# Taking the unread matmuls out from between the first stages' scores

## The chip, the cores and the metric

One Trainium2 chip, all 8 of its cores, one batch element on each. The cores don't talk to each other. The metric is the device time in microseconds of the slowest core.

## The reference

Per batch element, L = 1024 tokens of D = 256, with 16 heads of 16:

```
xn    = (x - mean) * rsqrt(var + eps) * gamma + beta
q,k,v = heads(xn @ W + b);  q, k = rope(q), rope(k)
probs = softmax(causal(q @ k.T / 4))
x     = layernorm(x + x + (probs @ v) @ Wo + bo)
xr,xk = mixes of x with the token before it
x     = layernorm(x + sigmoid(xr @ Wr.T) * (relu(xk @ Wk.T)**2 @ Wv.T))
```

## The kernel before, in words

The attention runs in 12 stages: three stretches of tokens (0 to 511, 512 to 767, 768 to 1023) times four groups of four heads. A stage makes its scores twice.

In the **first pass** (steps `M:n.i`, item i of stage n) TensorE multiplies 48 rows of `q_stack` by `k_stack` (line 1182, float16), adds the causal mask on the diagonal with two more matmuls (line 1190), and VectorE takes each row's maximum out of the bank (line 792). One item fills one of four PSUM banks, so item number m can't start before VectorE has read item m-4. For the first stretch of tokens a stage has 12 items: 2 for the first tile of 128 tokens (2 heads of 128 columns each), 2 for the second tile (2 heads of 256 columns), 4 for the third (one head of 384 columns), 4 for the fourth (512 columns); each head also gets 128 + 64 columns of mask. Heads with an odd number lie in partitions 64 and up, the even ones below, and some neighbouring items are issued in turn (`M:0.2+M:0.3`), so that both halves of the array run at once.

When VectorE has read a stage's last item, GpSimd splits the maxima into two float16 parts (lines 635 to 642), TensorE turns them (step `mturn`, line 1253), ScalarE copies them (line 991), and SyncE's queue writes them by two small DMAs (line 507) under the queries in `q_stack`. In the **second pass** (steps `W:i`, line 1205, 50 rows) the scores come out with the maximum already taken off, and ScalarE makes their exponentials (`probs`, line 968) out of one of three other banks. GpSimd cuts the diagonal (line 608), TensorE multiplies by the values (steps `V`, line 1273). Then follow the output projection and the feed-forward part.

Every engine follows a list of steps that is written out in the code, so no engine can overtake its own list. TensorE's begins

```
M:0.0 M:0.1 M:0.2+M:0.3 M:0.4+M:0.5 M:0.6+M:0.7 M:0.8 M:0.9+M:0.10 M:0.11+M:1.0 M:1.1 M:1.2 M:1.3 mturn:0 M:1.4
M:1.5 M:1.6 M:1.7+M:1.8 M:1.9 M:1.10 M:1.11+M:2.0 M:2.1 W:0 M:2.2+W:1 W:2 W:3 M:2.3 M:2.4+M:2.5 W:4 W:5 mturn:1
```

Ahead of this list stand the projections of q and k and of the values; eight times a value tile is copied out of its bank into `v_padded` by ScalarE (line 921, counted by `s_valuesout`). The list begins when six of the eight copies are made (`SCORED = 6`), the queries and keys have their products, and the first stacks have been loaded.

Between the items of the first pass that stand before `W:0` (26 of them: stages 0 and 1, and `M:2.0` and `M:2.1`) TensorE issues matmuls whose products nobody reads: two per item, of 512 columns, one from partitions 0 to 47 into bank 5 and one from partitions 64 to 111 into bank 6. The function is `keep_awake` (line 1220). Each call first waits for all eight value copies, as both banks have held values. Those into bank 5 are counted in `s_awake`, and `W:0`, the first step of the second pass, waits for them all, for the maxima of stage 0 (`s_mload`), for the rows of ones and for the value copies.

Earlier, before the first x tile arrives, TensorE also turns the identity matrix unread (`unread`, line 1078). These stay as they are.

Of the kernel before, what the change touches and what calls it, by code (L numbers as in the profile page):

```python
# [14 lines left out]
P = 128  # L15
# [4 lines left out]
NT = L // P  # L20
CH = 512
# [18 lines left out]
STACK = SLOTS * DH  # L40
SHIFT = 2

HALF = P // 2
# [16 lines left out]
S1_BANKS, S2_BANKS, ACC, DENSE = (0, 1, 2, 7), (3, 4, 5), 6, 7  # L60
# [90 lines left out]
def second_pass_units(t0, t1):  # L151
# [3 lines left out]
    for j in range(max(t0, t1 - t0)):  # L155
# [17 lines left out]
READ_BY = {"oturn": "onorm", "aturn": "atT", "oproj": "y", "yturn": "y1T", "kproj": "relu", "rproj": "gate",  # L173
           "kv": "ff"}
# [29 lines left out]
STEPS = {}  # L204
# [28 lines left out]

SECOND_PASS = min(i for i, s in enumerate(STEPS["PE"]) if s[0] in ("weights", "pv", *READ_BY))


def program(nc, x, vectors, wq, wk, wv, bo, wo, wr, wkk, wvv, cos, sin, out):
    ctx = ExitStack()  # L240
    with ctx:
        scope = [ctx]

        def sb(name, shape, dt=F32):
            return scope[-1].enter_context(nc.sbuf_tensor(name, shape, dt))
# [4 lines left out]
        def sem(name):  # L250
            return ctx.enter_context(nc.semaphore(name))

        banks = [ctx.enter_context(nc.psum_tensor(f"bank{i}", [P, CH], F32)) for i in range(8)]
# [18 lines left out]
        q_st = sb("q_stack", [P, PAIRS, L], F16)  # L272
        k_st = sb("k_stack", [P, PAIRS, L], F16)
# [89 lines left out]
        s_values, s_valuesout = sem("early_values"), sem("early_values_out")  # L363
# [6 lines left out]
        s2_filled = [sem(f"second_scores{s}") for s in range(N2)]  # L370
        s2_read = [sem(f"weights_made{s}") for s in range(N2)]
        s_highest, s_mhighpart, s_split = sem("highest"), sem("max_high_part"), sem("max_split")
        s_awake = sem("kept_awake")
        s_cut, s_pv = sem("diagonal_cut"), sem("values_summed")
        s_osum, s_orec, s_onorm = sem("sums_out"), sem("sums_reciprocal"), sem("attention_normalised")

# [5 lines left out]
        def probs_of(U):  # L382

            slot = U % RING
            return probs[:, slot] if slot < RING_KEPT else probs_late[:, slot - RING_KEPT]
# [38 lines left out]
        def width(e):  # L424
            return tiles_of(e) * P

        def tiled(buffer, e):

            b, t = FEED_PLACE[e]
            return buffer[:, b, t:t + tiles_of(e)]  # L430

        def turned(buffer, e):

            b, t = FEED_PLACE[e]
            return buffer[:, b, :, t * P:t * P + width(e)]

        with nc.Block() as block:
# [598 lines left out]
            def _(pe):  # L1036
# [65 lines left out]
                for k in range(KC):  # L1102
                    pe.matmul(banks[S2_BANKS[2]][:, 0:D], col[:, BV, k:k + 1].to_broadcast([P, P]), w_sb["o"][:, k, :],
                              start=(k == 0), stop=False)
# [17 lines left out]
                def opened(step):  # L1122

                    slot, use = S1_SLOT[step]
                    if use:
                        pe.wait_ge(s1_read[slot], use)
                    return bank_of(step)
# [6 lines left out]
                def open_scores(step):  # L1134

                    if step[0] == "max":
                        n, i = step[1:]
                        t, half, heads, w, diagonal = ITEMS[n][i]
                        g = STAGES[n][2]
                        for u in range(t // CT + 1):  # L1140
                            if (u, g) not in stacks:
                                stacks.add((u, g))
                                pe.wait_ge(s_stack[u][g], STACKED)
                        if diagonal and not masked:
                            masked.append(True)
                            pe.wait_ge(s_mask, 2)
                            pe.wait_ge(s_maskcopy, 16)
                        slot, use = S1_SLOT[step]
                        if use:
                            pe.wait_ge(s1_read[slot], use)  # L1150
                    else:
                        i = step[1]
                        U, heads = ENTRIES[i]
                        n = UNITS[U][0]
                        if U == FIRST_UNIT[n]:
                            pe.wait_ge(s_mload[n], MLOADED)
                        if step == FIRST_WEIGHTS:
                            pe.wait_ge(s_ones, 32)
                            if awake[0]:
                                pe.wait_ge(s_awake, awake[0])  # L1160

                            pe.wait_ge(s_mul["q"], 4)
                            pe.wait_ge(s_valuesout, NT)
                        slot, use = S2_SLOT[step]
                        if use:
                            pe.wait_ge(s2_read[slot], use)
# [44 lines left out]
                def scores(step, k):  # L1211
                    (first_scores if step[0] == "max" else second_scores)(step, k)

                awake = [0]

                def keep_awake():
                    pe.wait_ge(s_valuesout, NT)

                    for base, bank in ((0, S2_BANKS[2]), (HALF, ACC)):
                        ins = pe.matmul(banks[bank][:, :], q_st[base:base + STACK, 0, 0:P], k_st[base:base + STACK, 0, 0:CH],  # L1220
                                        start=True, stop=True, skip_group_check=True)
                        if bank != ACC:
                            ins.then_inc(s_awake, 1)
                            awake[0] += 1

                begun = set()

                for step in STEPS["PE"]:
                    kind = step[0]
                    if kind in ("max", "weights"):  # L1230
                        if step in begun:
                            continue

                        also = PARTNER.get(step)
                        open_scores(step)
                        for k in range(max(matmuls(step), matmuls(also) if also else 0)):
                            if k < matmuls(step):
                                scores(step, k)
                            if also and k == 0:
                                begun.add(also)  # L1240
                                open_scores(also)
                            if also and k < matmuls(also):
                                scores(also, k)
                        if max(STEPS["PE"].index(s) for s in (step, also or step)) < SECOND_PASS and kind == "max":
                            for _ in range(2 if also else 1):
                                keep_awake()
                    elif kind == "mturn":
                        n = step[1]
                        slot, use = S1_SLOT[step]
# [2 lines left out]
                        for t in range(STAGES[n][1] - STAGES[n][0]):  # L1252
                            ins = pe.transpose(banks[S1_BANKS[slot]][0:MROWS, t * P // 2:(t + 1) * P // 2].bitcast(F16),  # L1253
                                               mparts[:, t * MROWS:(t + 1) * MROWS], ident16[:, :])
                        ins.then_inc(s1_filled[slot], 1)
                    elif kind == "pv":
# [15 lines left out]
                        for h in range(HG):  # L1272
                            ins = pe.matmul(banks[ACC][VW * h:VW * (h + 1), o + part * w:o + (part + 1) * w],  # L1273
                                            v_pad[:, j, g * HG + h, :], probs_of(U)[:, h, part * w:(part + 1) * w],
                                            start=first, stop=U == LAST_UNIT[n], skip_group_check=True)
                        ins.then_inc(s_pv, 1)
                    elif kind == "oturn":
                        n = step[1]
                        pe.wait_ge(s_osum, n + 1)
                        bank = opened(step)  # L1280
                        for t in range(STAGES[n][1] - STAGES[n][0]):
                            ins = pe.transpose(bank[:, t * P:(t + 1) * P], osum[:, n % 2, t * P:(t + 1) * P], ident[:, :])  # L1282
                        ins.then_inc(fill_done(step), 1)
                    elif kind == "aturn":
# [5 lines left out]
                        bank = opened(step)  # L1290
                        for k in range(KC):
                            for t in range(tiles_of(e)):
                                at = k * width(e) + t * P
                                ins = pe.transpose(bank[:, at:at + P], oattn[:, FEED[e][0] + t, k * P:(k + 1) * P], ident[:, :])  # L1294
# [5 lines left out]
                    elif kind == "yturn":  # L1300
                        e = step[1]
                        pe.wait_ge(s_y1[e], 1)
                        bank = opened(step)
                        for k in range(KC):
                            for t in range(tiles_of(e)):
                                at = k * width(e) + t * P
                                ins = pe.transpose(bank[:, at:at + P], tiled(y1, e)[:, t, k * P:(k + 1) * P], ident[:, :])
                        ins.then_inc(fill_done(step), 1)
                    elif kind == "kproj":
# [3 lines left out]
                        bank = opened(step)  # L1313
                        for m in range(KC):
                            for k in range(KC):
                                ins = pe.matmul(bank[:, m * width(e):(m + 1) * width(e)], w_sb["kk"][:, k, m * P:(m + 1) * P],  # L1316
                                                turned(xk, e)[:, k, :], start=(k == 0), stop=(k == KC - 1))
# [53 lines left out]
```

## Time and profile before

| | us |
|---|---|
| median of 3 runs | 184.43 (183.11, 184.43, 186.42) |
| time of the profiled execution | 183.22 |
| its span on the slowest core (5) | 181.5 |
| spans of the eight cores | 180.6 to 181.5 |
| busy on core 5: TensorE, VectorE, ScalarE, GpSimd | 168.9, 147.2, 119.4, 67.0 |

The profiled execution's time is 1.7 us more than the span, which runs from the first to the last instruction of a core, and 1.2 us less than the median.

### The profile page before, as it was taken

How to read it: one execution, taken by the hardware profiler on the slowest of the kernel's cores; microseconds unless marked ns; L12 is line 12 of the kernel's file. 1: busy time of each engine (PE TensorE's matmuls, PEld its weight loads, DVE VectorE, ACT ScalarE, POOL GpSimd, SP SyncE). 2: the span in 40 equal slices, each digit the busy share in tenths (PEclk: the TensorE clock that was granted, in tenths of full speed). 3: DMA queues.
4: the chain of work that ended last, by engine and by line, in shares of the span. 5: the costliest groups of instructions: out<-in, count | busy, mean ns of one | idle time of the engine just before them, and what ended most of it. 6: DMA issues, size and time to landing. Idle time of an engine off the chain costs nothing.

```text
span 181.5 us, 4858 instructions; the slowest of 8 cores (180.6 to 181.5 us)
## 1 busy us (share of the span) xinstructions
PE 168.9 (93%) x1734; PEld 104.7 (58%) x1734; DVE 147.2 (81%) x321; ACT 119.4 (66%) x256; POOL 67.0 (37%) x147
## 2 busy tenths in 40 slices
PE   6979999988999999999999999999899999989970
PEld 6954547855555554545555564655566675548850
DVE  0647999779999999999999999999988302557892
ACT  3074772610195998987898877999885988942420
POOL 3426500541034369587255123324405407203031
PEclk9999999999999999999999999999999999999996
DMA  5798336799285000000000000000000010100012
GB/s 142 207 309 209 109 126 151 192 273 215 75 165 126 6 5 3 5 0 5 6 2 5 0 5 0 0 5 5 1 0 5 1 58 5 58 4 0 2 42 74
DMA packets 12030, 11.79 MB, mean 65 GB/s; under 512 B 1285, under 2 KB 11494, under 8 KB 12006
## 3 DMA queue, kind: packets, MB, share of 16 engines
q1 hardware_dynamic: 12006, 11.48, 23.9%
q8 instruction: 14, 0.23, 0.6%
q14 instruction: 10, 0.08, 0.2%
HBM read 7.09 MB, written 4.19 MB: 62 GB/s over the span
## 4 chain that ended last, share of the span: by engine, by line
PE 36%; DVE 10%; POOL 2%; issue 2%; ACT 1%; POOLq 0%; DVEq 0%; ACTq 0%
PE bank L1060 11%; PE bank L1273 9%; DVE mx L792 7%; PE bank L1205 4%; PE bank L1316 4%; PE bank L1182 4%; PE bank L1282 1%; PE bank L1294 1%; POOL z L646 1%; PE bank L1253 1%; PE bank L1190 1%; DVE stats L675 1%; DVE z L865 1%; ACT zo L894 0%; DVE mhigh L803 0%
## 5 line engine op out<-in xcount | busy, mean ns | idle before, releaser
L792 DVE TENSOR_REDUCE mx<-bank 128x1 f32<-128x512 f32 (+3 forms) x160 | 89.6, 626 | 3.2 <-PE bank L1190 2.3
L968 ACT ACTIVATE probs<-bank 128x512 f32<-128x512 f32 (+2 forms) x108 | 52.2, 546 | 12.2 <-PE bank L1205 10.6
L1182 PE MATMUL bank<-k_stack,q_stack 48*128 48x512 f16 (+3 forms) x192 | 42.5, 327 | 1.4 <-DVE mx L792 1.2
L1205 PE MATMUL bank<-q_stack,k_stack 50*128 50x256 f16 (+3 forms) x288 | 37.5, 272 | 0.3 <-ACT probs L968 0.2
L968 ACT ACTIVATE probs_late<-bank 128x512 f32<-128x512 f32 (+2 forms) x52 | 26.9, 576 | 3.7 <-PE bank L1205 3.6
L1273 PE MATMUL bank<-probs,v_padded 128*32 128x256 f32 (+2 forms) x432 | 27.6, 360 | 0.0
L1182 PEld LDWEIGHTS bank<-k_stack,q_stack 48*128 48x128 f16 x192 | 13.1, 93 | 17.8 <-issue 11.7
L608 POOL TENSOR_SCALAR_AFFINE_SELECT probs<-probs 128x512 f32<-128x512 f32 x21 | 13.3, 636 | 26.1 <-ACT probs L968 26.1
L1205 PEld LDWEIGHTS bank<-q_stack,k_stack 50*128 50x128 f16 x288 | 15.6, 94 | 9.9 <-issue 6.8
L1190 PE MATMUL bank<-mask 64*128 64x128 f16 (+2 forms) x192 | 20.9, 216 | 0.0
L1273 PEld LDWEIGHTS bank<-probs,v_padded 128*32 128x32 f32 x432 | 10.7, 108 | 9.2 <-issue 5.7
L1190 PEld LDWEIGHTS bank<-mask 64*128 64x128 f16 x192 | 13.4, 95 | 3.1
L1273 PE MATMUL bank<-probs_late,v_padded 128*32 128x256 f32 (+2 forms) x208 | 14.3, 374 | 0.1
L535 POOL TENSOR_SCALAR vare<-mv 128x2 f32<-128x2 f32 (+2 forms) x12 | 2.4, 202 | 30.2 <-DVE mv L680 30.1
L1220 PE MATMUL bank<-k_stack,q_stack 48*128 48x512 f16 x52 | 10.5, 377 | 0.5 <-ACT v_padded L921 0.5
L991 ACT ACTIVATE mturn<-bank 8x256 f16<-8x256 f16 (+1 forms) x12 | 5.2, 435 | 8.8 <-PE bank L1253 8.8
L608 POOL TENSOR_SCALAR_AFFINE_SELECT probs_late<-probs_late 128x512 f32<-128x512 f32 x11 | 7.0, 637 | 10.0 <-ACT probs_late L968 10.0
L1078 PE MATMUL bank<-ident 128*128 128x128 f32 x50 | 8.8, 356 | 1.6 <-POOL ident L562 1.6
L1078 PEld LDWEIGHTS bank<-ident 128*128 128x128 f32 x50 | 8.4, 192 | 1.6 <-POOL ident L562 1.6
L865 DVE SCALAR_TENSOR_TENSOR z<-r_sb,bank 128x512 f32<-128x512 f32 (+1 forms) x5 | 2.9, 580 | 7.5 <-PE bank L1060 7.4
L538 POOL TENSOR_TENSOR rdev<-vare,exponent 128x2 f32<-128x2 f32 (+2 forms) x12 | 8.5, 710 | 1.0
L1052 PE MATMUL bank<-xnT,w_k 128*128 128x512 f32 x16 | 7.6, 608 | 1.3 <-ACT xnT L887 1.3
(127 smaller groups left out, 262.1 us busy)
## 6 DMA issues: line engine op xcount, KB each, us to landing
k_stack<-k_parts SPq DMA_DIRECT2D x16, 96.0 KB, 3.6
q_stack<-q_parts SPq DMA_DIRECT2D x16, 96.0 KB, 3.7
k_parts<-parts_k SPq DMA_DIRECT2D x4, 256.0 KB, 3.2
q_parts<-parts_q SPq DMA_DIRECT2D x4, 256.0 KB, 4.1
out<-zo SPq DMA_DIRECT2D x3, 256.0 KB, 2.6
x_sb<-in_x SPq DMA_DIRECT2D x2, 256.0 KB, 2.8
x_sb<-in_x SPq DMA_DIRECT2D x1, 512.0 KB, 7.7
cos_sb<-in_cos SPq DMA_DIRECT2D x2, 256.0 KB, 6.5
```

What stands on the lines that cost most here:

```text
L538: pool.tensor_tensor(rdev[:, n, 0:tiles], vare[:, n, 0:tiles], exponent[:, 0:tiles], ALU.pow)\
L608: pool.affine_select(out=tile, in_=tile, compare_op=ALU.is_ge, fill=0.0, base=0, pattern=[[0, HG], [1, P]], channel_multiplier=-1).then_in ...
L792: dve.tensor_reduce(mx[:, n % 2, half, at:at + tiles * (number - 1) + 1:tiles], bank[:, 0:number * w].rearrange("p (h w) -> p h w", h=numb ...
L968: act.activation(probs_of(U)[:, heads[0]:heads[-1] + 1:2, 0:w], banks[S2_BANKS[slot]][:, 0:w * len(heads)] .rearrange("p (h t) -> p h t", ...
L1052: ins = pe.matmul(bank[:, :], w_sb[n][:, k, c * P:(c + 1) * P], xnT[:, u, k, :], start=(k == 0), stop=(k == KC - 1))
L1060: ins = pe.matmul(bank[:, t * D:(t + 1) * D], src[:, k, t * P:(t + 1) * P], w_sb[w][:, k, :], start=(k == 0), stop=(k == KC - 1))
L1078: pe.transpose(banks[S2_BANKS[2]][:, 0:P], ident[:, :], ident[:, :])
L1182: ins = pe.matmul(banks[S1_BANKS[slot]][:, k * w:(k + 1) * w], q_st[base:base + STACK, pair, t * P:(t + 1) * P], k_st[base:base + STACK, p ...
L1190: ins = pe.matmul(area[:, :, w - P + j * HALF:w], mask[base:base + HALF, 0, j, :], mask[base:base + HALF, 1, j, j * HALF:].unsqueeze(1) .t ...
L1205: ins = pe.matmul(banks[S2_BANKS[slot]][:, k * w:(k + 1) * w], k_st[base:base + STACK + SHIFT, pair, j * P:(j + 1) * P], q_st[base:base + ...
L1220: ins = pe.matmul(banks[bank][:, :], q_st[base:base + STACK, 0, 0:P], k_st[base:base + STACK, 0, 0:CH], start=True, stop=True, skip_group_ ...
L1273: ins = pe.matmul(banks[ACC][VW * h:VW * (h + 1), o + part * w:o + (part + 1) * w], v_pad[:, j, g * HG + h, :], probs_of(U)[:, h, part * w ...
```

## The change

`keep_awake`, its 52 matmuls, the wait for all value copies at the head of each call, and the semaphore `s_awake` with `W:0`'s wait for it are taken out. Nothing is moved, and nothing takes their place.

```
-SECOND_PASS = min(i for i, s in enumerate(STEPS["PE"]) if s[0] in ("weights", "pv", *READ_BY))
...
-        s_awake = sem("kept_awake")
...
                         if step == FIRST_WEIGHTS:
                             pe.wait_ge(s_ones, 32)
-                            if awake[0]:
-                                pe.wait_ge(s_awake, awake[0])
-
                             pe.wait_ge(s_mul["q"], 4)
                             pe.wait_ge(s_valuesout, NT)
...
-                awake = [0]
-
-                def keep_awake():
-                    pe.wait_ge(s_valuesout, NT)
-
-                    for base, bank in ((0, S2_BANKS[2]), (HALF, ACC)):
-                        ins = pe.matmul(banks[bank][:, :], q_st[base:base + STACK, 0, 0:P], k_st[base:base + STACK, 0, 0:CH],
-                                        start=True, stop=True, skip_group_check=True)
-                        if bank != ACC:
-                            ins.then_inc(s_awake, 1)
-                            awake[0] += 1
-
                 begun = set()
...
                             if also and k < matmuls(also):
                                 scores(also, k)
-                        if max(STEPS["PE"].index(s) for s in (step, also or step)) < SECOND_PASS and kind == "max":
-                            for _ in range(2 if also else 1):
-                                keep_awake()
```

## Rows read from the trace of the kernel before

**Rows 1.** The page: span, busy times, busy tenths in 40 slices, the chain's shares.

```profile
span 181.5 us, 4858 instructions; the slowest of 8 cores (180.6 to 181.5 us)
PE 168.9 (93%) x1734; PEld 104.7 (58%) x1734; DVE 147.2 (81%) x321; ACT 119.4 (66%) x256; POOL 67.0 (37%) x147
PE   6979999988999999999999999999899999989970
DVE  0647999779999999999999999999988302557892
PEclk9999999999999999999999999999999999999996
...
PE 36%; DVE 10%; POOL 2%; issue 2%; ACT 1%; POOLq 0%; DVEq 0%; ACTq 0%
```

**Rows 2.** Timeline of VectorE, core 5: start, duration, instruction, [idle before <- releaser].

```profile
36.48 0.43 DVE L792 TENSOR_REDUCE mx<-bank 128x2 f32<-128x256 f32 x1 [1.15 <-PE bank L1190]
37.69 13.59 DVE L792 TENSOR_REDUCE mx<-bank 128x2 f32<-128x256 f32 x26 [0.78 <-PE bank L1190]
51.62 8.67 DVE L792 TENSOR_REDUCE mx<-bank 128x2 f32<-128x512 f32 x17 [0.34 <-PE bank L1190]
```

**Rows 3.** Stretches, core 5: length, busy by engine, clock, DMA share, GB/s.

```profile
60.00:70.00 10.00, 10.00 (x140) 5.21 (x136) 9.96 (x20) 9.52 (x22) 6.18 (x11) 1.00 0.02 4
80.00:90.00 10.00, 9.84 (x144) 5.32 (x145) 9.93 (x23) 8.32 (x19) 5.24 (x10) 1.00 0.02 5
145.00:155.00 10.00, 10.00 (x84) 6.79 (x84) 1.87 (x6) 8.81 (x19) 3.75 (x7) 1.00 0.09 29
```

**Rows 4.** Timeline of TensorE and ScalarE around the first items, core 5.

```profile
35.99 0.28 PE L1182 MATMUL bank<-k_stack,q_stack 48*128 48x128 f16 x2
36.98 0.39 PE L1220 MATMUL bank<-k_stack,q_stack 48*128 48x512 f16 x2 [0.54 <-ACT v_padded L921]
36.55 0.37 ACT L921 ACTIVATE v_padded<-bank 128x256 f32<-128x256 f32 x1
```

**Rows 5.** The unread matmuls on core 5, and their busy time from 37 to 51 us.

```profile
L1220 PE MATMUL bank<-k_stack,q_stack x52: 373/376/387, 37.0 to 49.2; 48*128 48x512 f16 x52
37.00:51.00 14.00, 10.49 (x52) 1.00 0.74 178
```

**Rows 6.** Timeline of VectorE on core 0, core 6 and core 7, in this order.

```profile
37.45 13.60 DVE L792 TENSOR_REDUCE mx<-bank 128x2 f32<-128x256 f32 x26 [0.28 <-PE bank L1190]
...
37.05 13.94 DVE L792 TENSOR_REDUCE mx<-bank 128x2 f32<-128x256 f32 x27 [2.01 <-PE bank L1190]
...
37.53 13.59 DVE L792 TENSOR_REDUCE mx<-bank 128x2 f32<-128x256 f32 x26 [0.35 <-PE bank L1190]
```

**Rows 7.** Spans and mean clocks of the cores.

```profile
core 0: 181.4 us, clock 0.992
...
core 5: 181.5 us, clock 0.991
core 6: 181.3 us, clock 0.991
core 7: 181.5 us, clock 0.998
```

**Rows 8.** Timeline around the first step of the second pass, core 5, all engines.

```profile
45.93 1.32 SPq L507 DMA_DIRECT2D q_stack<-mturn  x2
47.30 0.45 SPq L467 DMA_DIRECT2D k_stack<-k_parts  x1
49.18 0.38 PE L1220 MATMUL bank<-k_stack,q_stack 48*128 48x512 f16 x1
49.64 0.09 PEld L1205 LDWEIGHTS bank<-q_stack,k_stack 50*128 50x128 f16 x1 [0.41 <-issue]
50.08 2.83 ACT L968 ACTIVATE probs<-bank 128x512 f32<-128x512 f32 x6 [4.17 <-PE bank L1205]
50.82 0.37 PE L1205 MATMUL bank<-q_stack,k_stack 50*128 50x512 f16 x1 [0.17 <-ACT probs L968]
52.52 0.43 SPq L467 DMA_DIRECT2D q_stack<-q_parts  x1
```

**Rows 9.** DMA issues of the whole span: size, median us from issue to landing.

```profile
k_stack<-k_parts SPq DMA_DIRECT2D x16, 96.0 KB, 3.6
mask<-mask SPq DMA_DIRECT2D x1, 64.0 KB, 2.0
```

**Rows 10.** TensorE alone by stretches: core 5 to 163 us, then core 0, then core 7.

```profile
50.00:52.00 2.00, 1.83 (x21) 1.00 0.70 90
52.00:54.00 2.00, 1.95 (x25) 1.00 0.92 231
...
161.00:162.00 1.00, 0.61 (x6) 1.00 0.00 0
162.00:163.00 1.00, 0.76 (x5) 1.00 0.00 0
...
10.00:11.00 1.00, 0.32 (x3) 1.00 1.04 340
11.00:12.00 1.00, 0.00 (x0) 1.00 1.09 319
...
180.00:181.00 1.00, 0.00 (x0) 0.91 0.24 82
```

**Rows 11.** Every engine at the end of core 5, by single microseconds.

```profile
175.00:176.00 1.00, 0.96 (x5) 0.50 (x3) 0.96 (x5) 0.38 (x1) 0.00 (x0) 1.00 0.00 0
178.00:179.00 1.00, 0.00 (x0) 0.00 (x0) 0.29 (x1) 0.00 (x0) 0.54 (x1) 0.66 0.21 72
```

## The prediction, made before the result was known

> **What bounds the kernel now.** I read the page first [rows 1]. TensorE is busy 93% of the span and has 36% of it in the chain of waits against VectorE's 10%, so a reader may think that 52 matmuls fewer must make it faster. The slices say where to look instead: the unread matmuls lie between 37 and 49 us [rows 5], and there the busy tenths of VectorE are 7 to 9. The timeline of VectorE [rows 2] settles it. From 37.69 us it takes 26 maxima in 13.59 us with no idle time between them. It was let go late twice only: 0.78 us before that run and 0.34 us after it, both times by the mask matmul that ends an item. From 51.62 us on it runs without a gap again, and the stretches show it at 9.9 of 10 us at 60 and at 80 us [rows 3]; near the end it has less to do (1.87 us in the ten from 145) and TensorE, with 10.00, is the bound. So in the stretch of the change the bound is VectorE, and what TensorE does there counts only where VectorE waits for it. Every later engine hangs on that chain: maxima, their turn, the load, the second pass. A start that is earlier by a while can therefore be carried to the end, since no engine but SyncE's queue works by anything else than these.
>
> **The unread matmuls themselves.** They take 10.49 us of TensorE's time as the profile counts it [rows 5]. Beside VectorE's unbroken run they are worth nothing: TensorE would wait there for a bank instead. The cover is VectorE's 13.59 us [rows 2]. What can be won is in the three places where VectorE, or a wait of TensorE, hangs on them.
>
> **The wait inside them, at the start.** M:0.0 starts at 35.99. The first call of `keep_awake` then waits for all eight value copies, the last of which runs from 36.55 for 0.37 us, and the unread matmul starts at 36.98 [rows 4]; queued behind it are M:0.1 and all that follows. Without it M:0.1 follows M:0.0 at once, some 0.2 us later; its bank is free and its stack is the one that M:0.0 used. VectorE, done with M:0.0 at 36.48 + 0.43 = 36.91, finds it ready. The gain is the gap, 0.78 us [rows 2]. But this is core 5. On the cores whose first item itself came late, the copies were already there: the gap is 0.28 us on core 0, 0.35 on core 7, and on core 6 there is none, its 27 maxima being one run [rows 6]. The other five have 0.78. Since the slowest core counts, this matters more than the size on core 5.
>
> **The wait of W:0 for them.** The last unread matmul starts at 49.18 and takes 0.38, to 49.56, and W:0's weights load at 49.64 [rows 8]. Without the wait, W:0 can follow M:2.1 at about 49.2, some 0.4 us earlier, if the maxima have landed. Their two DMAs were issued from 45.93, the second ending its issue 1.32 us later [rows 8], and no landing is shown for them. I bound it by other DMAs: the mask's 64 KB took 2.0 us, the stacks' 96 KB 3.6 [rows 9]. The second of the two starts at about 46.6, so they land between 48.6 and 50.2; the latter can't be, as W:0 began at 49.64. For 4 KB the lower end is the nearer row, so I take it: the maxima wait for TensorE. The gain is then up to 0.4 us in W:0 and in the first exponential (50.08). M:2.3 stands in the list behind W:3, and W:3 was held by the exponentials until 50.82 [rows 8]; that is where VectorE's second gap, 0.34 us, comes from. With the exponentials 0.4 us earlier against VectorE's chain it closes. Between 0 and 0.34 us; I take 0.34, on every core.
>
> **The sum.** By core: 181.5 - 0.78 - 0.34 = 180.4 on core 5, 181.4 - 0.28 - 0.34 = 180.8 on core 0, 181.5 - 0.35 - 0.34 = 180.8 on core 7, and 181.3 - 0 - 0.34 = 181.0 on core 6, which becomes the slowest [rows 6, 7]. The span falls from 181.5 to 181.0, by 0.5 us; the profiled time from 183.22 to 182.7. The median lies 1.2 us above the profiled time, so I forecast **183.9 us** for it. The bounds of this case are -0.2 (the second gap stays) and -1.1 (an execution in which no core's first item is late). Nothing is queued behind anything new: the change adds no wait, and SyncE's queue has the same steps.
>
> **What the unread matmuls may do besides: the clock.** At the granted clock of 1.00 TensorE is at the upper of its two levels (2.4 GHz), and it is there in every slice but the last. Without them, stage 0's scores and masks are: tile 1, 4 heads of 128 + 192 columns; tile 2, 4 of 256 + 192; tile 3, 4 of 384 + 192; tile 4, 4 of 512 + 192; together 8192 columns. At 2.4 GHz this is 3.4 us of streaming, if no two halves overlapped, beside 12 of 26 of 13.59 us = 6.3 us of maxima [rows 2]. TensorE would be streaming about half of the time, in pieces, with pauses well below a microsecond. Do rows show that it keeps its level so? For: the 0.61 and 0.76 us of work in single microseconds at 161 and 162 us were at 1.00, and so was core 0 with 0.32 us and then nothing from 10 to 12 us [rows 10]. On core 5 the last matmul is over just before 176 us and the clock falls within 178 to 179 us [rows 11]; on core 7 it is still 0.91 in the microsecond from 180 [rows 10]. So it takes an idle time of over 2 us to fall, and the change makes none. Against: in those stretches the work was float32 on 128 rows; nowhere does the trace show 48-row matmuls alone, at half density, for 13 us.
>
> The Trainium skill speaks against the change here: TensorE: Matmul & The Clock Gate, in the section "A second HAM failure mode: psum-queue depth-cycling", tells of a kernel that cycled through PSUM banks with 512-column matmuls and idled so often for short times that its clock went to and fro between the levels. This is what the first pass would look like after the change. By that rule the time would be the first rival's below; by the rows above it is the forecast. The trace of before can't decide, since its unread matmuls fill these pauses.
>
> **First rival, slower: the clock falls in the first pass.** At 1.2 GHz the 8192 columns of a stage take 6.8 us without overlap, against 6.3 of maxima; with the items that run in both halves at once it is less. So a stage loses 0 to 0.5 us, the 2.2 stages 0 to 1.1. The larger price is paid where the second pass begins: from 50 us TensorE is busy 1.83 and then 1.95 of 2 us [rows 10], so every microsecond at half clock there costs up to half a microsecond. I have no row of a rise; the only row of a change of level is the fall, over 2 and in one core over 4 us behind the last matmul. If the rise takes as long, 1.1 to 2.2 us are lost. Together 1.1 to 3.3 us, middle 2.2; less the 0.5 gained, 1.7: **186.1 us**. It decides against the change from 1 us at the lower level in the second pass on the slowest core. It would be slower by more than 2% (3.7 us) only if the level stayed low for some 8 us there, or fell again and again.
>
> **Second rival, the lead is lost.** Later work is bound by something that doesn't come earlier: SyncE's queue issues the late stacks back to back, or the slowest core is one that won nothing in both places. For it: from 47.30 to 52.95 its queue issues one after the other [rows 8]. Against: that queue begins behind the loads of the maxima, which themselves come earlier, and the maxima that need it come long after. The time is **184.4 us**.
>
> **Third rival, more than the sum:** TensorE's queue, freed, feeds VectorE better at other places, and no core's first item is late: -1.1 us or a little more, **183.2 us**. In rows 2 there are no more gaps to close, so this is the top.
>
> **How the numbers follow.** Chances: the forecast, with a gain of 0.2 to 0.9 us, 0.50; the lead lost 0.15; more than the sum 0.10; the clock rival 0.25. Three runs of the same kernel lay 3.3 us apart, so I widen the range by about 0.8 us below the third rival, to 182.4, and take in the first rival's 186.1 with some of that scatter, to 186.7. A measurement of this kernel tells about 2% from no change, which is 3.7 us, and every case's centre lies within: faster by over 2% needs what no row shows, 0.03; slower by over 2% is the far end of the clock rival, 0.09; within 2% 0.88.
>
> **What would show each step.** VectorE's timeline: no 0.78 us behind the first maximum on core 5 (right), or a gap there that another row releases (wrong). The run of maxima goes on over 51.3 without 0.34. W:0's weight load comes right behind M:2.1, within 0.1 us of its mask matmuls; if it still has idle time put down to issue, the landing was the bound. The granted clock in 36 to 60 us: 1.00 throughout is the forecast, anything less the first rival, and then 128x512 matmuls that take clearly longer than 376 ns. The prediction is wrong if the clock is down past 55 us, or if the slowest core's gain is over 1.1 us.

## The result, and the profile after

The changed kernel took 185.52 us (median of 20 runs), the kernel before 184.59 us (20 runs beside them); the ratio is 1.0067, 95% interval [1.0038, 1.0096]. So it is slower, by 1.2 us, where 183.9 and a small gain were forecast. Within 2% it is, as said; the direction is wrong. In some executions two or more cores ran disturbed, at a mean clock below 0.93; such executions, and those over 1.5% above the fastest of the same kernel, are left out of every ratio (the medians are of all), and disturbed cores of every reading.

The page of the changed kernel, to be read against [rows 1]. TensorE has 52 matmuls fewer and is busy for longer, 171.7 us and not 168.9; and the clock has a hole in slices 10 to 13, which is about 41 to 60 us.

```profile
span 183.8 us, 4754 instructions; the slowest of 8 cores (181.4 to 183.8 us)
PE 171.7 (93%) x1682; PEld 103.9 (57%) x1682; DVE 147.2 (80%) x321; ACT 119.7 (65%) x256; POOL 67.1 (37%) x147
PEclk9999999995556999999999999999999999999997
```

The stretches of core 0 (length, busy time of TensorE, weight loads, VectorE, ScalarE, GpSimd, then the granted clock): before the fall TensorE was shown busy for 1.6 to 1.7 of 2 us. Then the clock went to the lower level (0.50, 1.2 GHz) and stayed there through stretches in which TensorE is shown busy without a break.

```profile
36.00:38.00 2.00, 1.70 (x23) 0.78 (x16) 1.74 (x4) 0.71 (x2) 2.00 (x2) 1.00 1.07 274
38.00:40.00 2.00, 1.61 (x15) 0.72 (x14) 2.00 (x6) 0.00 (x0) 0.26 (x1) 1.00 0.82 225
40.00:42.00 2.00, 1.63 (x15) 0.75 (x13) 2.00 (x5) 0.00 (x0) 0.00 (x0) 0.83 1.12 297
48.00:50.00 2.00, 2.00 (x16) 1.09 (x15) 2.00 (x5) 1.09 (x2) 0.63 (x3) 0.50 0.78 153
56.00:58.00 2.00, 2.00 (x25) 1.18 (x28) 1.26 (x3) 0.60 (x1) 0.00 (x0) 0.50 0.57 139
58.00:60.00 2.00, 1.92 (x36) 1.08 (x25) 1.29 (x4) 0.67 (x2) 1.36 (x4) 0.91 0.02 4
```

All eight cores fell, between 38.9 and 41.4 us, and came back between 54.3 and 58.4 us: two of them after 13.7 us, six after 17.1 us. The longest idle time of TensorE on core 0 from 33 us to the fall at 41.3 us is 0.30 us:

```profile
40.81 0.21 PE L1177 MATMUL bank<-k_stack,q_stack 48*128 48x128 f16 x1 [0.30 <-DVE mx L790]
```

The scores at the lower level, in TensorE's groups from 42 to 54 us: a matmul of 512 columns now takes 611 ns; in [rows 5] the same shape took 376. (The changed kernel's file is shorter: its lines 1177, 1185, 790 and 1253 are lines 1182, 1190, 792 and 1273 of the kernel before.)

```profile
L1177 PE MATMUL bank<-k_stack,q_stack 48*128 48x512 f16 x6 | 2.7, 611 | 0.1
```

VectorE on core 0, which answers to [rows 2]. Both gaps of before are gone. M:0.1 now follows M:0.0 at once, so no gap comes behind the first maximum. Five new gaps stand in their place, each ended by a matmul of TensorE.

```profile
36.26 8.06 DVE L790 TENSOR_REDUCE mx<-bank 128x2 f32<-128x256 f32 x16 [1.15 <-PE bank L1185]
44.80 5.60 DVE L790 TENSOR_REDUCE mx<-bank 128x1 f32<-128x384 f32 x11 [0.48 <-PE bank L1185]
50.94 1.62 DVE L790 TENSOR_REDUCE mx<-bank 128x2 f32<-128x512 f32 x3 [0.55 <-PE bank L1185]
53.17 2.30 DVE L790 TENSOR_REDUCE mx<-bank 128x1 f32<-128x384 f32 x4 [0.61 <-PE bank L1185]
56.74 1.62 DVE L790 TENSOR_REDUCE mx<-bank 128x1 f32<-128x512 f32 x3 [1.27 <-PE bank L1185]
59.07 1.02 DVE L790 TENSOR_REDUCE mx<-bank 128x2 f32<-128x256 f32 x2 [0.71 <-PE bank L1185]
```

The gap of 1.27 us lies behind TensorE's first values step, 16 matmuls that at the lower level take 1.93 us; before, the same 16 took 1.07.

```profile
54.07 1.93 PE L1253 MATMUL bank<-probs,v_padded 128*32 128x256 f32 x16
```

**One measure for all that follows.** A core's span less the start of its first maximum leaves out how late its inputs came. Before it is 181.5 - 36.48 = 145.0 us on core 5 and 144.2 to 145.1 on the eight cores [rows 2, 6, 7]; in the changed kernel it is 183.8 - 36.26 = 147.5 on core 0, its slowest, and 145.9 to 147.5 on all.

```profile
core 0: 183.8 us, clock 0.947
core 1: 181.4 us, clock 0.960
```

### The profile page after: what moved, and what is told of

Read it like the earlier page. It is cut to its first block, busy times and chain, and to the rows that moved or that the text cites. A ratio compares the mean times of both kernels' runs of the same rounds, so it can differ in the third digit from the quotient of the medians.

```text
span 183.8 us, 4754 instructions; the slowest of 8 cores (181.4 to 183.8 us)
## 1 busy us (share of the span) xinstructions
PE 171.7 (93%) x1682; PEld 103.9 (57%) x1682; DVE 147.2 (80%) x321; ACT 119.7 (65%) x256; POOL 67.1 (37%) x147
## 4 chain that ended last, share of the span: by engine, by line
PE 36%; DVE 10%; POOL 2%; issue 2%; ACT 1%; POOLq 0%; DVEq 0%; ACTq 0%
PE bank L1058 11%; PE bank L1253 9%; DVE mx L790 7%; PE bank L1200 4%; PE bank L1296 4%; PE bank L1177 4%; PE bank L1262 1%; PE bank L1274 1%; POOL z L644 1%; PE bank L1233 1%; PE bank L1185 1%; DVE stats L673 1%; DVE z L863 1%; ACT zo L892 0%; DVE mhigh L801 0%
## 5 line engine op out<-in xcount | busy, mean ns | idle before, releaser
L1177 PE MATMUL bank<-k_stack,q_stack 48*128 48x512 f16 (+3 forms) x192 | 45.0, 353 | 1.9 <-DVE mx L790 1.2
L1200 PE MATMUL bank<-q_stack,k_stack 50*128 50x256 f16 (+3 forms) x288 | 38.8, 279 | 0.0
L1253 PE MATMUL bank<-probs,v_padded 128*32 128x256 f32 (+2 forms) x432 | 29.1, 376 | 0.0
L1177 PEld LDWEIGHTS bank<-k_stack,q_stack 48*128 48x128 f16 x192 | 13.1, 97 | 20.5 <-issue 12.4
L1185 PE MATMUL bank<-mask 64*128 64x128 f16 (+2 forms) x192 | 22.9, 239 | 0.0
L1185 PEld LDWEIGHTS bank<-mask 64*128 64x128 f16 x192 | 14.2, 105 | 4.6 <-issue 1.9
L673 DVE BATCH_NORM_STATS2 stats<-x_sb 128x6 f32<-128x256 f32 x8 | 2.8, 415 | 7.7 <-DMA x_sb<-in_x 7.7
```

Of the source, the lines that this page charges most:

```text
L1177: ins = pe.matmul(banks[S1_BANKS[slot]][:, k * w:(k + 1) * w], q_st[base:base + STACK, pair, t * P:(t + 1) * P], k_st[base:base + STACK, p ...
L1185: ins = pe.matmul(area[:, :, w - P + j * HALF:w], mask[base:base + HALF, 0, j, :], mask[base:base + HALF, 1, j, j * HALF:].unsqueeze(1) .t ...
L1200: ins = pe.matmul(banks[S2_BANKS[slot]][:, k * w:(k + 1) * w], k_st[base:base + STACK + SHIFT, pair, j * P:(j + 1) * P], q_st[base:base + ...
```

## The experiments

**Theory A** is the clock: the unread matmuls held TensorE's level, and their absence costs more than their waits did. **Theory B** is its rival without a clock: the waits paced the start, and an earlier M:0.1 and W:0 collide with loads or with ScalarE's list.

### The unread matmuls without their waits

```
-                            if awake[0]:                      (at W:0)
-                                pe.wait_ge(s_awake, awake[0])
...
+                        if (slot, use) == (2, 0) and awake[0]:   (W:2)
+                            pe.wait_ge(s_awake, awake[0])
...
-                        if max(...) < SECOND_PASS and kind == "max":
+                        if max(...) < SECOND_PASS and kind == "max" and step not in (('max', 0, 0), ('max', 0, 1), ('max', 0, 2)):
```

(`M:0.2` and `M:0.3` are issued together, so four items are spared.)

> Keeps the unread matmuls but takes away both places where something waits for them: none behind the first four items of stage 0, and the wait for their products stands at W:2 (the first to write that bank) and no longer at W:0. Theory A, the clock: the changed kernel lost its time only because the granted clock fell to 0.50 at 39 to 41 us and came back at 54 to 58. Then the clock is 1.00 here from 36 to 60 us on every core, VectorE's idle times of 0.78 and 0.34 us are gone, and the time is 0.2 to 1.1 us under before (ratio 0.994 to 0.999). Theory B, the waits paced the start: the earlier M:0.1 and W:0 collide with loads or with ScalarE's list, whatever the clock. Then this kernel is slower than before by about as much as the changed one, ratio 1.004 or more, with the clock at 1.00.

Measured: 183.52 us, ratio 0.9943 [0.9899, 0.9987]; and 0.9900 [0.9852, 0.9948] when it was measured again on another chip. VectorE's timeline on core 0 has 48 maxima without a gap from 35.72 us on:

```profile
35.72 24.74 DVE L792 TENSOR_REDUCE mx<-bank 128x2 f32<-128x256 f32 x48 [1.16 <-PE bank L1189]
```

The clock was 1.00 from 36 to 60 us on all cores. Span less first maximum is 143.4 to 143.5 on all eight, 1.6 us under before's core 5. Theory B is out: the same two waits are gone as in the changed kernel, and the kernel is faster. Against this kernel, the changed one lost 2.5 to 4.1 us per core.

Its cores, though, are not alike. In the profiled execution seven of them end by 180.1 us, and one at 181.6:

```profile
core 3: 180.1 us, clock 0.993
...
core 6: 181.6 us, clock 0.986
```

### The two waits one at a time

The first edit alone (the four items), and the second alone (the wait moved to W:2).

> Before, with the unread matmuls behind the first four items of stage 0 left out and W:0's wait as it was. It measures the first term of the forecast by itself. From the first maximum to the end of the core, before took 145.0 us on cores with the 0.78 us gap. Expected: no gap there, the 0.34 us gap at 51 us still there, 144.2 us.

> Before, with the wait for the unread products moved from W:0 to W:2 and nothing else. It measures the second term. Expected: the 0.78 us gap is there, the 0.34 us gap is gone; from the first maximum to the end 144.7 us. The kernel with both changes took 143.4 to 143.5 and not the 143.9 that the two terms make, so one of the two should give about 0.5 us more than its gap.

Each of the two was executed once, so only the cores' traces are read here and not the times. VectorE on core 2 of the first, span 180.2, and on core 5 of the second, span 180.3:

```profile
36.38 13.70 DVE L792 TENSOR_REDUCE mx<-bank 128x2 f32<-128x256 f32 x27 [1.15 <-PE bank L1190]
50.42 9.87 DVE L792 TENSOR_REDUCE mx<-bank 128x2 f32<-128x512 f32 x19 [0.34 <-PE bank L1190]
```

```profile
35.73 0.42 DVE L792 TENSOR_REDUCE mx<-bank 128x2 f32<-128x256 f32 x1 [1.16 <-PE bank L1189]
36.93 23.43 DVE L792 TENSOR_REDUCE mx<-bank 128x2 f32<-128x256 f32 x45 [0.78 <-PE bank L1189]
```

Each closes its own gap and leaves the other. The first is worth 145.0 - (180.2 - 36.38) = 1.2 us, and not 0.78; the second 145.0 - (180.3 - 35.73) = 0.4 to 0.5 us, for a gap of 0.34. Both together gave 1.6 us, which is about their sum. Most of what the first gives beyond its gap is in the idle times that the timeline merges: the first 27 maxima without the wait took 13.70 us from end to end, and on core 6 of before, which had no gap either, 13.94 [rows 6]. On core 6 the unread matmuls still stood before M:0.2, and the third maximum came 0.22 us late.

### Where the lower level costs

Two kernels on the base of the one without waits. In the first the unread matmuls stand only in stage 0 (`and step[1] == 0`), in the second only from stage 1 on (`step[1] >= 1`).

> As the kernel without waits, but unread matmuls in stage 0 alone (eight items of it). Theory A: the clock holds to about 43 us, falls some microseconds later (44 to 49), and the second pass begins at 0.50, as in the changed kernel; VectorE's gaps are those behind 50 us (about 0.6 and 1.3 us), not the earlier 0.5 us ones; ratio to before 1.000 to 1.007. Theory B: same as without waits.

> Unread matmuls only from stage 1 on, and the wait for them at W:2. Theory A: the clock falls at 39 to 41 us as in the changed kernel. If the unread matmuls can also lift it, it is back before the second pass begins near 50 us, VectorE loses only about 0.5 us, and the ratio is 0.996 to 1.001: most of the changed kernel's loss was made in the second pass. If they can only hold it, it stays at 0.50 to 54 to 58 us and the ratio is 1.004 to 1.010. Theory B: ratio 1.004 or more either way.

Stage 0 alone: 184.58 us, ratio 1.0016 [0.9985, 1.0048]. The clock fell at 43.5 to 46.3 us and returned at 53.8 to 57.2; the measure is 145.7 to 146.9. Stage 1 alone: 184.28 us, ratio 1.0009 [0.9968, 1.0051]. The clock fell at 39.6 to 41.8 as in the changed kernel, but returned at 46.4 to 48.6 on six cores and at 50.4 on two; the measure is 145.2 to 145.7 on the six and 146.3 and 146.4 on the two. TensorE on core 0 of the latter (length, busy time, clock), and VectorE there:

```profile
42.00:44.00 2.00, 2.00 (x16) 0.50 0.67 156
46.00:48.00 2.00, 2.00 (x22) 0.60 0.24 70
48.00:50.00 2.00, 2.00 (x30) 1.00 0.69 155
```

```profile
44.89 1.04 DVE L792 TENSOR_REDUCE mx<-bank 128x1 f32<-128x384 f32 x2 [0.84 <-PE bank L1189]
46.22 0.56 DVE L792 TENSOR_REDUCE mx<-bank 128x1 f32<-128x384 f32 x1 [0.29 <-PE bank L1189]
47.19 13.46 DVE L792 TENSOR_REDUCE mx<-bank 128x1 f32<-128x384 f32 x26 [0.41 <-PE bank L1189]
```

So the unread matmuls can lift the level as well as hold it: with them it came back at 46.4 to 50.4 us, and in the changed kernel at 54.3 at the earliest. The same VectorE gaps come back wherever the level is low. On core 0 of the kernel with stage 0 only, the last of the three beyond 49 us is shorter than the changed kernel's, as its clock was back at 55:

```profile
50.08 1.62 DVE L792 TENSOR_REDUCE mx<-bank 128x2 f32<-128x512 f32 x3 [0.55 <-PE bank L1189]
52.31 2.30 DVE L792 TENSOR_REDUCE mx<-bank 128x1 f32<-128x384 f32 x4 [0.60 <-PE bank L1189]
55.56 4.54 DVE L792 TENSOR_REDUCE mx<-bank 128x1 f32<-128x512 f32 x9 [0.95 <-PE bank L1189]
```

Both are near before's time although they have shed both waits (1.6 us). Against the kernel without waits, the low level of 7 us in the kernel with stage 1 costs 1.7 to 2.3 us on six cores, where about 0.5 was expected; the one of 10 us in the kernel with stage 0, which reaches from the first pass into the second, costs 2.3 to 3.0 us on seven. The two prices can't be added up to the changed kernel's. The changed kernel's first pass has nothing unread to do at the lower level and shows one gap of 0.48 us ahead of W:0 on core 0, where the kernel with stage 1 shows 0.84, 0.29 and 0.41. The greater part of the changed kernel's loss therefore lies in the second pass. Neither ratio's interval excludes 1, so the sizes rest on the cores' spans.

### How much of it is needed

One unread matmul per item and not two: `for base, bank in ((0, S2_BANKS[2]),)`.

> As the kernel without waits, but one unread matmul per item (partitions 0 to 47, into bank 5) and not two. Theory A, if how long TensorE streams is what keeps the level: it holds at 1.00 and the ratio is 0.994 to 0.999. If it wants more of the array at work (both halves at once): it falls within the first pass as in the changed kernel, ratio 1.003 to 1.010. Theory B makes no difference between this and the kernel without waits.

Neither side of this expectation held, as both happened. The six executions took 188.8 to 190.9 us beside a before of 184.75. In each, some cores kept the clock and others lost it. The profiled one:

```profile
core 1: 187.5 us, clock 0.939
core 2: 187.3 us, clock 0.937
...
core 5: 184.4 us, clock 0.952
core 6: 179.9 us, clock 0.998
```

Cores that kept it are as good as without waits (core 6: 143.6). Those that lost it had it back only after 17 to 20.5 us and needed 149.1 to 150.7, which is 3 us more than the changed kernel. So an unread matmul is free at the upper level and not at the lower, where TensorE is what VectorE waits for. One per item is worse than none.

The same number of columns, but over all 128 partitions, a product of the mask (mostly zeros) with itself:

```
-  pe.matmul(banks[bank][:, :], q_st[base:base + STACK, 0, 0:P], k_st[base:base + STACK, 0, 0:CH],
+  pe.matmul(banks[bank][:, :], mask[:, 0, 0, :], mask[:, :, :, :].rearrange("p a b c -> p (a b c)"),
```

> One unread matmul of 512 columns per item as in the kernel with one per item, but over all 128 partitions (the mask, mostly zeros) and not over 48. If how much of the array works counts for the level, and not only how long it streams, the clock holds at 1.00 on all cores here, where the kernel with 48 rows lost it on six of eight; spans as without waits (179 to 180 where the start is not late), ratio 0.992 to 0.998. If only the time of streaming counts, it falls here on most cores too, with spans of 184 to 187.

In the profiled execution the clock held through this stretch on all eight cores, where 48 rows lost it on six. The time was not that of the kernel without waits: ratio 1.0110 [0.9997, 1.0224], and 145.9 to 146.2 on the cores. VectorE on core 3:

```profile
36.25 8.31 DVE L792 TENSOR_REDUCE mx<-bank 128x2 f32<-128x256 f32 x16 [1.16 <-PE bank L1189]
51.29 0.69 DVE L792 TENSOR_REDUCE mx<-bank 128x2 f32<-128x512 f32 x1 [0.59 <-PE bank L1189]
52.44 7.74 DVE L792 TENSOR_REDUCE mx<-bank 128x2 f32<-128x512 f32 x15 [0.46 <-PE bank L1189]
```

My reading, which wasn't tried apart, is that a matmul on 128 rows leaves no half of the array for the scores beside it, and that this makes the gaps.

Both halves, 256 columns each:

> The kernel without waits with both unread matmuls per item, each of 256 columns and not 512: as many columns in all as in the kernel with one per item, but in both halves of the array at once. If it is work in both halves that holds the level, it holds on all cores (spans 179 to 182); if it is the total, some cores fall and others don't, as with one per item, and those that fall end at 184 to 188.

In the profiled execution three of eight cores lost the clock between 41 and 49 us, for 3.4 to 6.8 us, and paid about 0.6 us for it (143.9 to 144.1); the others were at 143.4 to 143.6. That execution is among the best. In 8 of the 11, one to three cores have a mean clock of 0.945 to 0.954 and a span of 182.2 to 184.1 us, much like the cores of the changed kernel. The ratio, 0.9965 [0.9918, 1.0012], leaves out most of these; the median of all 11 is 185.12 us beside 184.53 for before. With the same columns in all, one per item took 189.27, so the total of the columns alone doesn't tell; but this version doesn't hold the clock reliably either.

### A second place where the clock is lost

The late core 6 of the kernel without waits had lost its clock at 12.6 us, long before the place of the change: TensorE idled there for 1.57 us, and its projections ran at the lower level, 4 matmuls in 3.59 us against 1.96 on core 5. Its first maximum came at 38.16 us and not at 35.6 to 36.6. The length of the idle time doesn't decide it by itself: on core 3 of the same execution it was 1.86 us and the clock stayed, and in the kernel with the first wait gone core 6 lost it with 1.33 us. (Timeline of TensorE, cores 5, 6 and 3.)

```profile
11.52 1.96 PE L1052 MATMUL bank<-xnT,w_k 128*128 128x512 f32 x4 [1.53 <-ACT xnT L887]
...
12.38 3.59 PE L1052 MATMUL bank<-xnT,w_k 128*128 128x512 f32 x4 [1.57 <-ACT xnT L887]
...
12.51 1.96 PE L1052 MATMUL bank<-xnT,w_k 128*128 128x512 f32 x4 [1.86 <-ACT xnT L887]
```

The edit, on top of the kernel without waits: `WARM_TURNED` from 2 to 10, eight more unread transposes ahead of that gap.

> The kernel without waits and eight more unread transposes of the identity ahead of the first projection (ten and not two), where TensorE idles 0.7 to 1.6 us; the one core of the profile of the kernel without waits that lost the clock at 12.5 us ended 1.5 us after the others. If idle time there is the cause, no core falls at 12 to 16 us, and the time is 0.5 to 1.5 us under the kernel without waits: ratio to before 0.986 to 0.992. If the extra transposes delay the projection instead, the first maximum comes later on all cores and the ratio is 0.995 or more.

> The same with eight more early unread transposes: no core with a clock at 0.50 before the end, hence first maxima within 35.3 to 37.2 us; ratio 0.985 to 0.991, and under the kernel without waits by 0.5 to 1.5 us.

Ratios to before: 0.9884 [0.9809, 0.9959], and 0.9861 [0.9819, 0.9903] when measured again, where its six executions lay within 181.44 to 181.81 (median 181.68) beside 184.53. No core of the two profiles had a clock of 0.50 before its last matmul. The first projection still waited, for up to 1.74 us, so the transposes shorten the idle time on some cores only. The cores of the second profile end within 1.1 us:

```profile
core 4: 180.1 us, clock 0.992
core 5: 180.0 us, clock 0.999
core 6: 179.0 us, clock 0.999
core 7: 179.1 us, clock 0.991
```

This version has the lowest ratio of all. That the extra transposes keep the clock up there is shown; by what, is left open. It is also the likely reason why three runs of before lay 3.3 us apart: in most of before's later executions some core ended at 182.4 us or later with a mean clock of 0.976 to 0.991, and in the profiled one none did.

Beside it, the kernel without waits and the changed kernel once more on the same chip:

> The kernel without waits once more, beside the next one on the same chip. From the first maximum to the end 143.4 to 143.5 us; some cores start late, with the clock at 0.50 near 12 to 16 us; ratio 0.990 to 0.998.

> The changed kernel once more beside them: from the first maximum to the end 145.9 to 147.6 us, the clock at 0.50 from 39 to 41 until 54 to 58 us on all cores, ratio 1.003 to 1.010.

Both came out so: 143.4 to 143.5 with one core late by a clock lost at 13.8 us; and 145.96 to 147.35, ratio 1.0059 [1.0021, 1.0098]. The intervals of the kernel without waits (0.9900, as above) and of the one with more transposes (0.9861) overlap; what sets the latter apart is that none of its six executions had a late core, while seven without waits, those with no disturbed core, spread from 181.50 to 184.27. Against the changed kernel the best one is 185.09 to 181.68, 1.8% less.

## Why the prediction was wrong, point by point

- **VectorE is the bound of the stretch, and the unread matmuls lie free beside it:** right for before, and shown by the kernel without waits, which keeps nearly all of them and has no gap at all. It stays right only while the clock is up.
- **The first wait, 0.78 us:** the mechanism is right, the size too small; alone it gave 1.2 us. The term left out the 0.22 us at the third maximum, which the merged row of VectorE hid.
- **W:0's wait, 0.34 us:** right, 0.4 to 0.5 us. The maxima had landed, as I took it: on core 5 of the kernel with the wait at W:2, W:0's weights load 0.1 us ahead of the last unread matmul.
- **The sum by core:** on the kernel that only takes the waits away, 1.6 us on a core with both gaps and not 1.1. The slowest core is one that starts late, as said, but the reason was not in the rows I read: an early loss of clock.
- **"So it takes an idle time of over 2 us to fall, and the change makes none": this is the step that failed.** The rows I took it from were true but answered another question. They show how long an idle TensorE kept its level at the start and at the end of the kernel; the level fell here, on all sixteen cores of two profiles, with no idle time over 0.30 us ahead of it, on core 0 while TensorE was shown busy 80 to 85% of each stretch. Nor does the 2 us hold for an idle TensorE: near 12 us the level was lost beside idle times of 1.57 and 1.33 us. I had named the doubt myself (48 rows, half density, nothing like it in the trace), and still gave the clock rival 0.25. With no row of the new state, the rival with a known direction should have had at least as much as the forecast.
- **The first rival's price:** 1.1 to 3.3 us were worked out and 2.5 to 4.1 measured against the kernel without waits. The first pass was priced well (0 to 1.1; on core 0 one gap of 0.48 us ahead of W:0). The second pass was too cheap, since I let the level rise after 2.2 to 4.4 us, and it took until 54 to 58 us; on core 0, where W:0 now starts at 48.2 us, that is 10 us into the second pass, with TensorE shown busy all the time. The point from which it decides, 1 us, was far exceeded. Its time, 186.1, lies 0.6 us above the measured 185.52, and that is in part luck: it took 2.2 us for the loss and 0.5 for the gain, where 2.5 to 4.1 and up to 1.6 were measured, and the two misses work against each other.
- **The lead is lost, more than the sum:** neither. VectorE's lead does carry to the end when nothing else is touched: the first wait's 1.2 us are in the spans.
- **The Trainium skill**, TensorE: Matmul & The Clock Gate, "A second HAM failure mode: psum-queue depth-cycling": it spoke against the change, and by its direction it was right. The trace agrees in so far as the level was lost with only short idle times, of 0.30 us at most, between groups of matmuls; that these pauses are the cause isn't shown, as the rows at work mattered too (128 against 48). It differs in the form: no going to and fro, but one fall and one return on each core, beside the fall at the end.

## What to carry to other kernels

Work on TensorE that looks useless may be what holds its clock; before taking it out, ask whether the trace shows the remaining work alone anywhere, and if it doesn't, don't argue from idle times elsewhere. Separate such filler from its side effects: here its waits cost 1.6 us and could go while it stayed. A filler that holds the level on some cores only can cost more than none, as one per item did here, so compare the spans of all cores over several runs, and look for the core that starts late before looking at the average one.

## What the runs showed that I had not expected

- On core 0 the level fell at 80 to 85% of shown busy time (1.70, 1.61, 1.63 of 2 us) and stayed down through 2.00 of 2 us. The busy time that the profile shows for TensorE doesn't tell whether the clock will hold.
- In the profiled executions, one unread matmul per item over 128 rows held the clock through the stretch of the change on eight of eight cores; one as long over 48 rows, in one half, on two of eight.
- The same program on the same chip kept the level on some cores and lost it on others, with over 7 us between their ends.
- Near 12 us, an idle time of 1.57 us lost the level on one core, and 1.86 us on another core of the same execution didn't.
